# GpSimd's first product of a tile waits for VectorE's passes over the exponentials, and row maxima are given out as soon as the last scores are read

## The edit

GpSimd's product for the first head of a tile now also waits until VectorE has finished all `keep` passes of the tiles before. The row maxima are taken out of `first_guess` into `take_max`, which runs right after the last scores of the tile are read, with a wait that keeps the two slots of `row_max` apart; `first_guess` keeps its place.

```diff
--- before.py
+++ after.py
@@ -847,6 +847,9 @@
                     n = plan.keys[s]
                     pool.wait_ge(probed, PRIMED + 3 * R * m + 2 * R + r + 1)
                     pool.sem_inc(pool_turns)
+                    if r == 0:
+                        pool.wait_ge(kept_ready, PRIMED + R * m)
+                        pool.sem_inc(pool_turns)
                     pool.wait_ge(near_read, PRIMED + R * m + (r - 1 if r >= 2 else 0))
                     pool.sem_inc(pool_turns)
                     nc.gpsimd.tensor_tensor(near[:, r % 2, 0:n], side[:, r, 0:n], gap_of(s, r, n), ALU.mult).then_inc(near_ready, 1)
@@ -1062,13 +1065,16 @@
                     V.tensor_scalar(gap_of(s, r, plan.keys[s])[:, k0:k0 + n], ps_s[:, ch % 2, 0:n], SCALE, None, ALU.mult, ALU.max,
                                     accum_out=part_max[:, r, k0 // CHUNK:k0 // CHUNK + 1]).then_inc(scores_read, 1)
 
-                def first_guess(s):
+                def take_max(s):
+                    dve.wait_ge(gap_ready, PRIMED + R * NB * g + (R * (s - 1) if s >= 2 else 0))
                     dve.wait_ge(scores_read, PRIMED + CH * g + plan.chunk0[s + 1])
                     if plan.chunks[s] > R:
                         last = V.tensor_reduce(row_max[:, s % 2], part_max[:], AX, ALU.max)
                     else:
                         last = V.tensor_copy(row_max[:, s % 2], part_max[:, :, 0])
                     last.then_inc(max_ready, 1)
+
+                def first_guess(s):
                     dve.wait_ge(max_ready, PRIMED + NB * g + s + 1)
                     if plan.search[s]:
                         V.tensor_tensor(thr[:, s % 3], row_max[:, s % 2], guess[:, 0, plan.tile[s]], ALU.subtract).then_inc(thr_ready[0], 1)
@@ -1216,6 +1222,7 @@
                 dve.wait_ge(guess_in, PRIMED + 16 * g + 16)
                 for piece in pieces(0):
                     read_scores(0, piece)
+                take_max(0)
                 first_guess(0)
                 for k in range(NB + 3):
                     mine = 0 <= k - 1 < NB and plan.search[k - 1]
@@ -1232,7 +1239,10 @@
                         old = [k - 3] if k >= 3 else []
 
                         def between(reads):
+                            more = bool(ahead)
                             some(reads)
+                            if more and not ahead:
+                                take_max(k + 1)
                             if old:
                                 normalize(old.pop())
 
@@ -1240,7 +1250,7 @@
                             candidates(k - 1, r, between)
                             if r == 2 and here:
                                 better_guess(k, 1)
-                        some(8)
+                        assert not ahead
                         if k + 1 < NB:
                             first_guess(k + 1)
                         rounds(k - 1)
@@ -1248,6 +1258,8 @@
                         if 0 <= k - 3 < NB:
                             normalize(k - 3)
                         some(8)
+                        if k + 1 < NB:
+                            take_max(k + 1)
                         if here:
                             better_guess(k, 1)
                         if k + 1 < NB:
```

## The computation

```python
draft = jnp.einsum('bhqd,bhkd->bhqk', qr, kr)
draft = draft + jnp.where(causal_future, neg, 0.0)
num_remain = max(min(Sq, 128), Sq - int(Sq * 0.9))      # 205 of 2048
_, draft_indices = jax.lax.top_k(draft, num_remain)
mask = mask.at[b_idx, h_idx, s_idx, draft_indices].set(0.0)
mask = jnp.where(causal_future[None, None, :, :], neg, mask)
scores = jnp.einsum('bhqd,bhkd->bhqk', qr, kr) / np.sqrt(HD) + mask
attn = jax.nn.softmax(scores, axis=-1)
out = jnp.einsum('bhqk,bhkd->bhqd', attn, v)
```

## Where the time went without the edit

| what | value |
|---|---|
| time, median of 3 executions | 6355.47 us (6354.22 to 6358.25) |
| the profiled execution: own time, span | 6349.3 us, 6347.3 us |
| VectorE busy | 4357.8 us, 69% of the span |
| ScalarE, TensorE, GpSimd busy | 49%, 61%, 29% |
| `keep` (L1197), 480 passes | 1093.7 us busy, 2331 ns each |
| products `near` (L852), 480 | 1244.2 us busy, 2600 ns each |
| reads of scores (L1062), 768 | 670.8 us busy, 910 ns each |
| VectorE idle before the reads of scores | 347.8 us |
| VectorE idle for ScalarE's probes (L1081) | 85.2 us |
| VectorE idle for TensorE's sum of a tile (L1214) | 48.3 us |
| TensorE idle for the inverse from VectorE (L938) | 851.8 us |

### One profiled run, no edit

The page is one execution under the profiler, slowest core; times in us unless marked ns, Lnnn a source line. Parts: engine busy times, 40 slices in busy tenths (PEclk is TensorE's granted clock), DMA queues, the critical chain, the costliest instruction groups (busy, mean ns, idle before and its releaser), DMA issues. The chain is left out here.

```text
span 6347.3 us, 82473 instructions
## 1 busy us (share of the span) xinstructions
PE 3890.8 (61%) x20996; PEld 1967.7 (31%) x20996; DVE 4357.8 (69%) x16193; ACT 3127.9 (49%) x5068; POOL 1837.1 (29%) x999
## 2 busy tenths in 40 slices
PE   6488885665365536654355565566525655665999
PEld 5344442232133213322133233223312332232444
DVE  2222227887798779878887898789868987886000
ACT  1011115775377536755475677567626765774000
POOL 0000003442244224423243444244314433442000
PEclk8788885665556555655566556556655665565999
DMA  2311110000000000000000000000000000001211
GB/s 94 117 41 40 40 38 5 3 4 16 2 4 4 17 2 4 3 17 3 2 4 16 4 4 4 17 4 4 12 6 4 4 12 8 4 4 72 73 67 60
DMA packets 84895, 133.13 MB, mean 21 GB/s; under 512 B 24748, under 2 KB 63296, under 8 KB 79713
## 3 DMA queue, kind: packets, MB, share of 16 engines
q1 hardware_dynamic: 53478, 80.75, 3.7%
q10 hardware_dynamic: 30876, 46.65, 2.0%
HBM read 82.53 MB, written 44.83 MB: 20 GB/s over the span
## 5 line engine op out<-in xcount | busy, mean ns | idle before, releaser
L852 POOL TENSOR_TENSOR near<-side,gap 128x512 f32<-128x512 fp8e4 (+14 forms) x480 | 1244.2, 2600 | 2124.7 <-DVE cand L1111 1052.1
L997 ACT ACTIVATE junk<-gap,thr 128x512 fp8e4<-128x512 f32 (+14 forms) x960 | 1202.0, 1252 | 228.2 <-DVE thr L1096 184.3
L882 PE MATMUL at_ps_s<-at_kt,at_qt 32*128 32x512 f32 (+3 forms) x2560 | 1004.9, 920 | 401.3 <-DVE gap L1062 360.6
L1197 DVE SCALAR_TENSOR_TENSOR prob<-gap,cut,prob 128x512 f32<-128x512 f32 (+14 forms) x480 | 1093.7, 2331 | 106.4 <-DVE flag L1160 84.7
L914 PE MATMUL at_ps_o<-pt,v_sb 128*32 128x128 f32 x8704 | 601.0, 360 | 662.1 <-ACT pt L981 654.4
L902 PE MATMUL at_ps_t<-at_id_sb,prob 128*128 128x128 f32 x4352 | 957.6, 372 | 0.0
L1111 DVE MAX8 cand<-near 128x8 f32<-128x128 f32 (+20 forms) x5280 | 931.9, 253 | 6.6 <-issue 1.6
L1062 DVE TENSOR_SCALAR_CACHE_REDUCE gap<-at_ps_s 128x1024 f32<-128x1024 f32 (+7 forms) x768 | 670.8, 910 | 347.8 <-PE at_ps_s L889 235.0
L841 POOL TENSOR_SCALAR gap<-gap,row_max 128x1792 f32<-128x1792 f32 (+15 forms) x512 | 592.1, 1173 | 914.0 <-DVE row_max L1068 509.1
L997 ACT ACTIVATE side<-gap,thr 128x512 fp8e4<-128x512 f32 (+14 forms) x480 | 600.4, 1251 | 481.3 <-DVE thr L1101 469.0
L902 PEld LDWEIGHTS at_ps_t<-at_id_sb,prob 128*128 128x128 f32 x4352 | 679.5, 190 | 266.1 <-issue 234.8
(11 more groups left out here) (164 smaller groups left out, 3987.9 us busy)
## 6 DMA issues: line engine op xcount, KB each, us to landing
qk_d<-qk SPq DMA_DIRECT2D x16, 1024.0 KB, 3.9
xin<-x SPq DMA_DIRECT2D x16, 512.0 KB, 3.9
xt_d<-xt ACTq DMA_DIRECT2D x16, 512.0 KB, 2.7
h_xt<-xt_d ACTq DMA_DIRECT2D x4, 2048.0 KB, 13.9
w_sb<-wqk SPq DMA_DIRECT2D x8, 1024.0 KB, 6.6
at_kt<-qk_d SPq DMA_DIRECT2D x8, 1024.0 KB, 5.1
at_qt<-qk_d SPq DMA_DIRECT2D x128, 64.0 KB, 1.9
at_d<-ot ACTq DMA_DIRECT2D x128, 64.0 KB, 1.6
```

What stands on the lines that cost most here:

```text
L852: nc.gpsimd.tensor_tensor(near[:, r % 2, 0:n], side[:, r, 0:n], gap_of(s, r, n), ALU.mult).then_inc(near_ready, 1)
L882: mm = pe.matmul(ps_s[:, ch % 2, k:k + w], qt[rows, s % 4], kt[rows, k0 + k:k0 + k + w], start=True, stop=not diagonal, skip_group_check=True)
L997: nc.scalar.activation(signs, gap_of(s, r, N), ACT.Sign, bias=thr[:, s % 3, r:r + 1], scale=-ODD, accum_out=sums[:, s % 2, n, r:r + 1], sa ...
L1197: V.scalar_tensor_tensor(prob_of(s, r, N), gap_of(s, r, N), cut[:, s % 2, r:r + 1], prob_of(s, r, N), ALU.is_le, ALU.mult, accum_out=den[: ...
```

## Timing with the edit

The edit saved 5.6% of the run time.

| what | before | after |
|---|---|---|
| time, median of 4 executions | 6354.85 us | 5994.88 us |
| lowest to highest | 6348.89 to 6358.25 | 5990.42 to 5999.41 |
| ratio, with 95% interval | | 0.9435 (0.9418 to 0.9451) |
| span of the profiled execution | 6347.3 us | 5994.1 us |
| VectorE busy | 4357.8 us | 3918.8 us |

The kernel is 5.65% faster. VectorE has 439 us less busy time and 86 us more idle time.

A forecast was written before the change was run, and what follows sets the result against it. VectorE was taken to bound the attention. 6355 - 437 (keep passes) + 35 (later first product) - 40 (earlier maxima) + 25 (waits for scores) = about 5940 us, with a range of 5860 to 6060 us.

The forecast's parts named there:

- The passes give back 437 us: VectorE's 480 keep passes, freed of GpSimd's first two products, take about 1.42 us each, not 2.33: 437 us less.
- The later first product costs 35 us, in the widest tiles only: Before the first candidates, VectorE waits for GpSimd's later first product, up to 1.3 us in the widest tiles: 35 us.
- The second product is hidden behind the first candidates: GpSimd's second product of a tile runs while VectorE takes the first candidates; no cost was counted.
- VectorE's waits for scores grow by 25 us: TensorE and ScalarE have slack where VectorE keeps, but VectorE's waits for scores grow by some 25 us.
- The earlier maxima give 40 us: The turning of gaps ends before VectorE settles the cut; of 60 us lost there, perhaps 40 come back.
- a wait for both first products in full: Rival: VectorE waits out both first products, 528 us against 437 gained, about 6445 us; chance of a slower kernel 0.03.
- two streams that slow each other: Keep passes and GpSimd's first products slow each other: 5.67 against 2.07 us per pass, 9.93 against 7.7 per pair.

## Review

### Why the prediction was right in the main and where it missed

The main cause is shown: **VectorE's keep passes, which multiply the exponentials with the mask and read two tensors from SBUF, and GpSimd's products had to take turns, and most of a tile's first two products held one pass up for nearly their own length.** In the kernel before, 211 of the 480 passes were over a fifth longer than the shortest of their width; one of 1792 keys took 5.67 us in place of 2.07, and a product of 2048 keys, the kind beside it, takes 3.85 alone. Putting the wait in front of the first product makes a pass take 1416 ns in place of 2331, which is 441 us over 480 passes. With the wait alone and the rest of the kernel as before, the time fell by 391.5 us, from 6345.37 to 5953.83 us; with nothing delayed but the second input of keep taken away, passes took 1409 ns and the time of a single execution was 5915.36 us, beside 6347.25 for the kernel before.

The prediction was 5940 us in a range of 5860 to 6060; measured were 5994.88, against 6354.85 before. Step by step:

- *The passes give back 437 us.* Right: 441 us. It rested on passes that ran when GpSimd was idle, in the same trace, and on VectorE being the engine that everything waits for.
- *The later first product costs 35 us, in the widest tiles only.* The mechanism was right, the size too small: 82.5 us, nearly all of it before the first candidates of 104 of the 120 tiles, at most 1.6 us each. Two things were missed. The step took 2.3 us of other VectorE work ahead of the candidates in every tile; by that the widest tile waits 3.85 - 2.3 = 1.55 us and not 1.3, and the wide tiles, as an estimate, some 46 us in all. And the work is not the same everywhere: some 2.7 us in the widest tiles, but 0.47 us in a tile of 384 keys, where no scores are left to read, so that narrow tiles waited as well (0.72 us there).
- *The second product is hidden behind the first candidates.* Right: before the candidates of the later products VectorE waited some 3 us in all.
- *VectorE's waits for scores grow by 25 us.* Wrong in direction: its idle time before the reads of scores fell from 347.8 to 310.1 us. The reading, which the rows bear out, is that TensorE goes on to the next scores while VectorE waits for the first product, so that a part of one wait is taken out of the other. With GpSimd released one pass earlier the wait for the product fell by 39 us and that for scores rose by 12; with two passes earlier, by 79 and 34.
- *The earlier maxima give 40 us.* **This is the step that failed.** Given out early alone, without the wait, they made the kernel 44.5 us slower (6389.82 against 6345.37 us, ratio 1.0068, 1.0045 to 1.0090). The stalls in `settle` did go, 107 us of them, but GpSimd's turning of gaps, begun earlier, now collides with `first_guess` and `better_guess`, and the products with the taking of the maxima, so VectorE's busy time stayed the same to 4 us; and VectorE waits 44 us longer, 34 of them for ScalarE's probes. The wait alone, without the earlier maxima, gave a span 36.2 us shorter than the whole change.

With the measured sizes the sum closes: -441 for the passes, +82 for the first product, -38 for scores, +44 for the maxima is -353 us, and the spans of the two profiles differ by 353.2 us. As the last term comes from another kernel, that it closes so well is in part chance. The terms missed by +47, -63 and +84 us, and the total by only 55: that it came so close is luck in part, as the miss on scores cancels most of the one on the maxima.

The rival that was named, a wait for both first products in full (6445 us), did not come about: VectorE waited 82.5 us for products, not 528.

How the prediction pictured the collision, two streams that slow each other, was too loose, though its sum did not depend on it. When GpSimd was released after two of four passes, the pass in progress kept its 2.08 us and only the next one was long, 5.66 us, by nearly one product; released after three of four, no pass was longer at all (1417 ns) although the fourth was still running, and the kernel took 5958.72 us.

### What to carry to other kernels

Where VectorE is the bottleneck and reads two tensors from SBUF, look at the same line when GpSimd is idle and when it is busy: if the passes differ by the length of a GpSimd instruction, they take turns, and either the GpSimd instruction is moved under VectorE work that reads one tensor or PSUM (here candidates and reads of scores), or the pass is given one input (which helped keep, but not every operation with one input runs free, as shown below). Here it was enough to hold GpSimd back until the last such pass was under way. Moving a GpSimd instruction to another place only helps if what VectorE does there does not collide too: operations on four elements per partition did, and stalls moved onto thresholds that ScalarE waits for went with a kernel that was 44.5 us slower.

### What the runs showed of the hardware

A VectorE operation on four elements per partition can stand for nearly a whole GpSimd instruction. The timeline of the kernel after:

```profile
2953.72 7.84 POOL L841 TENSOR_SCALAR gap<-gap,row_max 128x2048 f32<-128x2048 f32 x4 [7.82 <-DVE row_max L1072]
```

```profile
2953.58 2.36 DVE L1117 MAX8 cand<-near 128x8 f32<-128x139 f32 x11
2955.85 1.82 DVE L1080 TENSOR_TENSOR thr<-row_max,guess 128x4 f32<-128x4 f32 x1
2957.60 0.69 DVE L1128 MAX8 best<-cand 128x8 f32<-128x88 f32 x4
```

GpSimd's four passes are 7.84 / 4 = 1.96 us each, so the second ends at 2957.64. The threshold's operation, 164 ns where it is free, is issued at 2955.85 and ends at 2957.67, with that pass. The eleven MAX8 ahead of it and the four behind it, with one input, run through the same passes unhindered.

Not every operation with one input does. In the kernel before, the first operation of `settle` reads one tensor of four elements per partition, and takes 170 ns where it is free:

```profile
3150.49 7.41 POOL L841 TENSOR_SCALAR gap<-gap,row_max 128x1920 f32<-128x1920 f32 x4 [8.71 <-DVE row_max L1068]
```

```profile
3154.86 1.22 DVE L1138 TENSOR_SCALAR small<-sums 128x4 f32<-128x4 f32 x1
```

GpSimd's third pass ends at 3150.49 + 3 x 1.85 = 3156.04, and the operation at 3156.08. Its mean over 120 tiles was 564 ns. The copy of the row maxima, with one input too, had a mean of 431 ns in the kernel after and 162 before. What sets these apart from MAX8 and from keep with one input was not tried.

The time in which an engine is held up stands in the records as busy time, on both engines: GpSimd's products had a mean of 2600 ns before, 2248 where they were alone and 2735 when released after two of four passes. So some 440 us of VectorE's busy time before were waiting and not work.
